# Sixteen written-out batches of an attention stage, ten of them folded into a hardware loop of five passes

## The chip, the cores and the metric

The kernel runs on one core of a Trainium2 chip. A core has five engines with an instruction queue each: TensorE (PE in the profile, with its weight loads as PEld), VectorE (DVE), ScalarE (ACT), GpSimd (POOL) and SyncE (SP), which here only starts transfers. Each engine reads its own program in order; they meet through semaphores. The metric is the device time of one execution in microseconds (us), lower is better; a time is the median of several runs.

## The reference, cut to what matters

The input is 16 sequences ("batches") of 512 tokens with 128 channels. Four layers follow one another, each with a residual sum and a layer norm. The third one is the one that the change touches:

```python
x = _layernorm(x + _L0_attn_ref(x, ...))      # stage 1, attention_one
x = _layernorm(x + _L0_ffn_ref(x, ...))       # stage 2, experts "b"
x = _layernorm(x + _L1_attn_ref(x, ...))      # stage 3, attention_two
x = _layernorm(x + _L1_ffn_ref(x, ...))       # stages 4 and 5, experts "d" and finish
# in _L1_attn_ref, for each of 16 heads of a batch:
logits = jnp.einsum('bihd,bjhd->bhij', q, k) * scale + pos_bias[None]
attn = jax.nn.softmax(logits, axis=-1)
out = jnp.einsum('bhij,bjhd->bihd', attn, v).reshape(B, S, D)
```

## The kernel before, in words

The kernel is written by hand on the level of the five queues: each stage has one program per engine, every wait and every signal is in the source, and nothing reorders them. So the order of the work is the order of the code.

Stage 3 (`attention_two`, the stretch from about 825 to 1970 us) treats the 16 batches one after another. A batch has 16 heads in 4 groups and 4 blocks of 128 tokens, which makes 64 tiles of 128x512 scores. The work of a batch is laid out in 32 slots with two tiles each. In a slot PE writes the scores of two tiles that lie 32 tiles ahead (`scores`, into `c_s`), the scores turned round of two tiles of now (`below`, `c_u`), adds the position bias and the row maxima to them (`biased`, 8 small matmuls from `spread_line`), and multiplies earlier tiles by the values (`values`, `c_o`). DVE finds the row maxima of two tiles (`tops`, a fused add and maximum, `c_sums`), ACT takes the exponentials of two (`exps`, `c_pT`). Into fixed slots `others` puts the rest: the maxima of a group are turned by PE (`tops_turn`), rounded by ACT (`tops_high`) and DVE (`tops_low`, `c_mT`), sent by SP to memory and back as rows of `spread_line` (`tops` of SP), since `biased` needs them; the output of a group is turned and normed; the tail of the last batch (output projection, layer norm, choice of an expert, `route_*`) and the front of the batch after next (`front_*`: residual sum, norm, q, k, v) fill up the slots. POOL splits q and k into parts, takes the powers for the norms, gathers and scatters.

A wait names a semaphore and the count that it must have reached. The count is worked out from the batch's number, for instance `ALL * s.b + n + 1`. `Step` carries the batch's number `b`, its half `b // 2` and its parity, which picks one of two buffers. `Own` counts the operations of DVE (and of POOL's `split`) that a later one of the same engine has to wait for. Where `s.b` is a Python number, every count is a constant in the instruction. Where the code stands in a hardware loop (`Fori`), `s.b` is an expression of the loop's register, and the counts are registers that REGISTER_ALU instructions (ALU_OP and FUSED_REGOPS in the trace) fill before the instruction that waits. `Own.enter` and `Own.leave` give such a loop the number of signals of a pass.

`bodies` (L1243 to L1246) runs the body of stage 3 for all 16 batches, written out. The other stages already are loops of this sort with a few steps written out before and after: stage 1 (`loop` at L261 ff., back branch at L272) has five passes of two batches, stages 2 and 4 (L897) five passes of four blocks, stage 5 (L2035) three passes of four batches.

Of the kernel before, what the change touches and what calls it, by code (L numbers as in the profile page):

```python
# [20 lines left out]
NB, N, W = 16, 512, 128  # L21
# [20 lines left out]
ROUND = 12582912.0  # L42
LIMIT = 20.0
A_OWN = 42
E_OWN = 36

# [18 lines left out]
def at(b, mod=2):  # L66
    return Step(b, b // mod, b % mod, mod)

def steps(i, first, mod=2):  # L70

    return [Step(i * mod + (first + j), i + first // mod, j, mod) for j in range(mod)]

def need(eng, sem, n):

    if not (isinstance(n, int) and n <= 0):
        eng.wait_ge(sem, n)

def apart(eng, passed):

    eng.sem_inc(passed, 1)
# [91 lines left out]
def clear_spare(eng, name, io, done):  # L176
    eng.dma_start(io[name][bass.ds(SPARE, GROUP), :].rearrange("(p t) w -> p (t w)", t=T), io["zeros"]).then_inc(done, 16)

def attention_one(nc, g, keep):  # L180
# [9 lines left out]
    with ExitStack() as ctx:  # L190
# [73 lines left out]
        def loop(eng, step, own=None, first=-1):  # L264
# [7 lines left out]
            with eng.Fori(0, NB // 2 - 3) as i:  # L272
                if own:
                    own.enter(i, A_OWN)
                for s in steps(i, 6):
# [838 lines left out]
def attention_two(nc, g, keep):  # L1114
# [22 lines left out]
    def sem(name):  # L1137
        return g.sem(f"c_{name}")

    with ExitStack() as ctx:  # L1140
# [58 lines left out]
        def split(s, eng, engine, ops):  # L1199

            for w in range(2):
                eng.wait_ge(sem("qk_taken"), 2 * s.b + w + 1)
                need(eng, sem(f"parts_out{w}"), 16 * s.b)
                for a in range(PARTS - 1):
                    apart(eng, sem("split_passed"))
                    ops.did(engine.tensor_copy(parts[w][:, a], qk[:, w]))
                    ops.wait()
                    dst = qk[:, w] if a == 0 else parts[w][:, 2]
                    ins = engine.tensor_tensor(dst, qk[:, w], parts[w][:, a], ALU.subtract)
                    if a == 0:  # L1210
                        ops.did(ins)
                        ops.wait()
                    else:
                        ins.then_inc(sem("parts_ready"), 1)
# [23 lines left out]
            def __init__(self, tail, nxt, front):  # L1238
                self.tail, self.nxt, self.front = tail, nxt, front

        def bodies(body):

            for b in range(NB):  # L1243
                body(at(b), Flags(b > 0, b < NB - 1, b < NB - 2))

        with nc.Block() as block:  # L1246

            @block.sync
            def _(sp):
# [53 lines left out]
                def store(s):  # L1303
                    sp.wait_ge(sem("x3_ready"), s.b + 1)
                    sp.dma_start(io["x3_d"][bass.ds(s.b, 1)].rearrange("o p t w -> p (o t) w"), x3[:]
                                 ).then_inc(sem("x3_out"), 16)
# [31 lines left out]
                    stack(at(0), j)  # L1338
                tops(at(0), 0)
                clear_spare(sp, "zs_d", io, sem("spare_clear"))  # L1340
                bodies(body)
                store(at(NB - 1))
                sp.wait_ge(sem("x3_out"), 16 * NB)
                sp.wait_ge(sem("spare_clear"), 16)
# [2 lines left out]
            @block.gpsimd  # L1347
            def _(pool):
                def gather(s):
                    need(pool, sem("x2_ready"), s.b)  # L1350
                    need(pool, sem("y_in"), 16 * T * s.b)
                    apart(pool, sem("pool_passed"))
                    nc.gpsimd.tensor_copy(rows[:], keep.rows[:, bass.ds(T * s.b, T)]).then_inc(sem("rows_ready"), 1)
                    pool.wait_ge(sem("rows_ready"), s.b + 1)
                    apart(pool, sem("pool_passed"))
                    for t in range(T):
                        pool.indirect_dma_start(
                            out=yb[:, t, :], out_offset=None, in_=io["ys_d"],
                            in_offset=bass.IndirectOffsetOnAxis(ap=rows[:, t:t + 1], axis=0)
                        ).then_inc(sem("y_in"), 16)  # L1360

                def tail_power(s):
                    pool.wait_ge(sem("var_ready"), s.b + 1)
                    nc.gpsimd.tensor_tensor(rstd[:], ve[:], keep.minus_half[:], ALU.pow).then_inc(sem("rstd_ready"), 1)  # L1364

                def front_power(s):
                    pool.wait_ge(sem("front_var_ready"), s.b + 1)
                    nc.gpsimd.tensor_tensor(front_rstd[:], front_ve[:], keep.minus_half[:], ALU.pow).then_inc(sem("front_rstd_ready"), 1)

                def scatter(s):  # L1370
                    pool.wait_ge(sem("slot_ready"), s.b + 1)
                    pool.wait_ge(sem("rows_clear"), 16 * (s.b + 1))
                    apart(pool, sem("pool_passed"))
                    for t in range(T):
                        pool.indirect_dma_start(  # L1375
                            out=io["zs_d"], out_offset=bass.IndirectOffsetOnAxis(ap=slot[:, t:t + 1], axis=0),
                            in_=xs[:, t, :], in_offset=None).then_inc(sem("scat"), 16)

                def selector():
                    pool.wait_ge(sem("pick_in"), 16)  # L1380
                    nc.gpsimd.tensor_copy(pick[:], pick_f[:]).then_inc(sem("pick_ready"), 1)

                def body(s, on):

                    if on.front:
                        gather(s.ahead().ahead())
                    if on.tail:
                        tail_power(s.back())
                    if on.front:
                        front_power(s.ahead().ahead())  # L1390
                    if on.tail:
                        scatter(s.back())
                    if on.front:
                        split(s.ahead().ahead(), pool, nc.gpsimd, ops)

                ops = Own(pool, sem("pool_own"))
                gather(at(0))
                for k in range(2):
                    nc.gpsimd.memset(vst[k][:], 1.0).then_inc(sem("vst_ones"), 1)
                front_power(at(0))  # L1400
                gather(at(1))
                selector()
                front_power(at(1))
                split(at(1), pool, nc.gpsimd, ops)
                bodies(body)
                tail_power(at(NB - 1))
                scatter(at(NB - 1))
                pool.wait_ge(sem("scat"), 16 * T * NB)

            @block.tensor  # L1410
            def _(pe):
# [191 lines left out]
                for n in range(2 * LEAD):  # L1603
                    scores(at(0), n)
                    if n == TILES + 2:
                        pe.wait_ge(sem("qk_taken"), 4)
                        tops_turn(at(0), 0)
                pe.wait_ge(sem("pick_ready"), 1)
                bodies(body)
                s = at(NB - 1)  # L1610
                values(s, SETS - 1, 0)
                values(s, SETS - 1, 1)
# [10 lines left out]
            def _(act):  # L1623
# [6 lines left out]
                def tops_high(s, j):  # L1630
                    act.wait_ge(sem("m_ps"), group_of(s, j) + 1)
                    need(act, sem("m_out"), 16 * group_of(s, j))
                    nc.scalar.copy(mT[:, 0, :], mT_ps).then_inc(sem("m_high"), 1)
# [78 lines left out]
                front_qk(at(1), 0)  # L1712
                front_qk(at(1), 1)
                tops_high(at(0), 0)
                bodies(body)
                s = at(NB - 1)
                out_copy(s, GROUPS - 1)
                tail_turn(s)
# [4 lines left out]
            def _(dve):  # L1723
                v = nc.vector
                own = Own(dve, sem("own"), sem("dve_passed"))
# [58 lines left out]
                def tops_low(s, j):  # L1784
                    dve.wait_ge(sem("m_high"), group_of(s, j) + 1)
                    v.tensor_tensor(mT[:, 1, :], mT_ps, mT[:, 0, :], ALU.subtract).then_inc(sem("m_ready"), 1)
# [97 lines left out]
                def early(s, p, on):  # L1884

                    if on.tail and p == 10:
                        tail_sum(s.back())
                    if on.tail and p == 18:
                        route_tops(s.back())
                    if p == 29:  # L1890
                        out_norm(s, 2)
# [59 lines left out]
                def body(s, on):  # L1951
                    for p in range(SLOTS):
                        early(s, p, on)
                        u = 2 * (p + LEAD)
                        if u < ALL:
                            tops(s, u)
                            tops(s, u + 1)
                        elif on.nxt:
                            tops(s.ahead(), u - ALL)
                            tops(s.ahead(), u - ALL + 1)  # L1960
                        others(s, p, on)
# [14 lines left out]
                for n in range(2 * LEAD):  # L1976
                    tops(at(0), n)
                    if n == TILES + 4:
                        tops_low(at(0), 0)
                bodies(body)  # L1980
                s = at(NB - 1)
                out_norm(s, GROUPS - 1)
                tail_sum(s)
# [14 lines left out]
def finish(nc, g, keep):  # L1998
# [10 lines left out]
    with ExitStack() as ctx:  # L2009
# [21 lines left out]
        def loop(eng, step, own=None):  # L2031
# [3 lines left out]
            with eng.Fori(0, NB // 4 - 1) as i:  # L2035
                if own:
                    own.enter(i, E_OWN)
                for s in steps(i, 4, 4):
# [265 lines left out]
```

## Time and profile before

| | |
|---|---|
| time, median of 3 runs | 2266.63 us (2265.67 to 2270.51) |
| the profiled execution | 2270.51 us, of which the trace's span is 2268.7 us |
| mean granted TensorE clock | 0.925 |
| PE busy, DVE busy, ACT busy, POOL busy | 82%, 65%, 47%, 35% of the span |
| stage 3 | about 825 to 1970 us |
| ten middle batches (3 to 12) of stage 3 | 728.9 us |

The page of the profile gives busy time by engine, the span in 40 slices, the DMA queues and the costliest groups of instructions. The time of the profiled execution is 1.8 us more than its span, and it was the slowest of the three runs shown, 3.9 us (0.17%) above their median.
### The profile page before, as it was taken

How to read it: one execution, taken by the hardware profiler on the slowest of the kernel's cores; microseconds unless marked ns; L12 is line 12 of the kernel's file. 1: busy time of each engine (PE TensorE's matmuls, PEld its weight loads, DVE VectorE, ACT ScalarE, POOL GpSimd, SP SyncE). 2: the span in 40 equal slices, each digit the busy share in tenths (PEclk: the TensorE clock that was granted, in tenths of full speed). 3: DMA queues.
4: the chain of work that ended last, by engine and by line, in shares of the span. 5: the costliest groups of instructions: out<-in, count | busy, mean ns of one | idle time of the engine just before them, and what ended most of it. 6: DMA issues, size and time to landing. Idle time of an engine off the chain costs nothing. (4 is left out here: it accounts for less than half of the span.)

```text
span 2268.7 us, 46879 instructions
## 1 busy us (share of the span) xinstructions
PE 1857.9 (82%) x15436; PEld 953.6 (42%) x15436; DVE 1481.3 (65%) x4594; ACT 1076.7 (47%) x2723; POOL 800.9 (35%) x811
## 2 busy tenths in 40 slices
PE   8477878777568588898898988988888999679896
PEld 6255556555446323333333333333333333246554
DVE  6268878887521376786778777786677777233277
ACT  3355655556123235555555555555555565323221
POOL 4458888888510212122221222122221220100166
PEclk9689999999789779999999999999999999889999
DMA  3553322332168323332333234332333332144333
GB/s 110 161 186 107 108 87 89 110 107 96 35 190 242 113 78 108 94 114 74 110 98 111 70 110 116 95 114 72 109 95 113 86 97 82 59 134 163 127 98 98
DMA packets 147093, 247.66 MB, mean 109 GB/s; under 512 B 20628, under 2 KB 49316, under 8 KB 146356
## 3 DMA queue, kind: packets, MB, share of 16 engines
q1 hardware_dynamic: 137828, 220.80, 31.7%
q0 software_dynamic: 9072, 24.41, 3.9%
q8 instruction: 105, 1.72, 0.3%
q14 instruction: 88, 0.72, 0.1%
HBM read 198.16 MB, written 121.96 MB: 141 GB/s over the span
## 5 line engine op out<-in xcount | busy, mean ns | idle before, releaser
L1781 DVE CUSTOM_DVE_ANT_0 c_sums<-c_s,bias 128x512 f32<-128x512 f32 x1024 | 663.5, 686 | 249.1 <-PE c_s L1419 176.5
L1628 ACT ACTIVATE c_pT<-c_u 128x512 f32<-128x512 f32 x1024 | 571.7, 596 | 510.7 <-PE c_u L1437 425.6
L1437 PE MATMUL c_u<-spread_line,c_pick 128*32 128x512 bf16 x4096 | 325.1, 395 | 38.5 <-DMA spread_line<-tops_d 38.4
L1451 PE MATMUL c_o<-c_pT,c_vst 128*32 128x256 f32 x4096 | 319.5, 389 | 14.5 <-ACT c_pT L1628 11.3
L1419 PE MATMUL c_s<-c_kst,c_qst 64*128 64x512 bf16 x1024 | 242.5, 402 | 23.5 <-DVE c_tops L1781 18.7
L1427 PE MATMUL c_u<-c_qst,c_kst 64*128 64x512 bf16 x1024 | 227.9, 388 | 25.3 <-issue 12.7
L521 ACT ACTIVATE v<-a_bank,gain 128x64 f32<-128x64 f32 x768 | 165.7, 344 | 54.4 <-DVE vp L735 54.3
L1451 PEld LDWEIGHTS c_o<-c_pT,c_vst 128*32 128x32 f32 x4096 | 122.3, 112 | 139.0 <-issue 30.4
L1375 POOL DMA_INDIRECT zs_d<-c_xs,c_slot x64 | 63.2, 988 | 303.9 <-DMA zs_d<-in_zeros 255.1
L387 PE MATMUL a_bank<-wv,xT 128*128 128x512 f32 x256 | 154.6, 691 | 18.9 <-ACT v L521 14.4
L1437 PEld LDWEIGHTS c_u<-spread_line,c_pick 128*32 128x32 bf16 x4096 | 62.1, 95 | 240.8 <-issue 191.7
L588 POOL TENSOR_TENSOR q<-q,vp 128x1024 f32<-128x1024 f32 x48 | 125.0, 2603 | 104.7 <-DVE vp L735 103.6
L1419 PEld LDWEIGHTS c_s<-c_kst,c_qst 64*128 64x128 bf16 x1024 | 59.1, 93 | 214.8 <-DVE c_tops L1781 104.5
L599 POOL TENSOR_TENSOR s<-q,v 128x1024 f32<-128x1024 f32 x48 | 143.0, 2979 | 0.2
L529 ACT COPY oT<-a_bank 128x512 f32<-128x512 f32 x128 | 69.5, 586 | 148.4 <-PE a_bank L408 148.3
L735 DVE TENSOR_TENSOR vp<-a_bank,ez 128x512 f32<-128x512 f32 x96 | 64.9, 687 | 102.1 <-PE a_bank L387 100.3
L416 PEld LDWEIGHTS a_bank<-wo,oT 128*128 128x128 f32 x1024 | 123.8, 195 | 14.3 <-issue 14.3
L416 PE MATMUL a_bank<-wo,oT 128*128 128x128 f32 x1024 | 126.2, 277 | 0.0
L751 DVE TENSOR_TENSOR o<-o,r 128x1024 f32<-128x1024 f32 x64 | 124.3, 1961 | 0.0
L2075 POOL DMA_INDIRECT e_routed<-us_d,rows x64 | 62.8, 981 | 171.9 <-POOLq L2191 154.3
L408 PE MATMUL a_bank<-ident,o 128*128 128x128 f32 x512 | 79.8, 306 | 52.9 <-DVE o L751 52.2
L1364 POOL TENSOR_TENSOR c_rstd<-c_ve,minus_half 128x4 f32<-128x4 f32 x16 | 16.7, 1045 | 278.6 <-DVE c_ve L1750 278.6
(263 smaller groups left out, 2900.3 us busy)
## 6 DMA issues: line engine op xcount, KB each, us to landing
xs_d<-in_zeros SPq DMA_DIRECT2D x16, 2048.0 KB
zs_d<-in_zeros SPq DMA_DIRECT2D x16, 2048.0 KB
spread_line<-tops_d SPq DMA_DIRECT2D x256, 64.0 KB
parts_d<-c_parts SPq DMA_DIRECT2D x32, 384.0 KB
c_kst<-parts_d SPq DMA_DIRECT2D x256, 48.0 KB
c_qst<-parts_d SPq DMA_DIRECT2D x256, 48.0 KB
d_w<-in_wd SPq DMA_DIRECT2D x24, 384.0 KB
b_w<-in_wb SPq DMA_DIRECT2D x24, 321.0 KB
```

Of the source, the lines that this page charges most:

```text
L387: nc.tensor.matmul(v_ps[h][:], xT[s.par][:, t, :], wv[:, 512 * h:512 * h + 512], start=True, stop=True).then_inc(sem("v_ready"), 1)
L416: mm = nc.tensor.matmul(y_ps[:, t * W:(t + 1) * W], oT[t % 2][:, k, :], wo[:, k, :], start=(k == 0), stop=(k == HA // P - 1))
L521: ins = nc.scalar.activation(dst[:, h * A:(h + 1) * A], v_ps[half][:, k * A:(k + 1) * A], ACT.Copy, scale=gain[s.par][:, t, h:h + 1])
L588: nc.gpsimd.tensor_tensor(q[:, t, :], q[:, t - 1, :], vp[t % 2][:], ALU.add).then_inc(sem("q_ready"), 1)
L599: nc.gpsimd.tensor_tensor(s1[s.par][:, t, :], q[:, t - 1, :], v2[t % 2][:], ALU.add).then_inc(sem("s1_ready"), 1)
L751: v.tensor_tensor(heads(o[t % 2][:]), heads(o[t % 2][:]), r[s.par][:, t, :].unsqueeze(2).to_broadcast([P, H, A]), ALU.mult).then_inc(sem(" ...
L1419: nc.tensor.matmul(s_ps[bank_of(n)][:], qst[rows_of(h), h // 2, t * P:(t + 1) * P], kst[rows_of(h), h // 2, :], start=True, stop=True).the ...
L1427: nc.tensor.matmul(u_ps[bank_of(n)][:], kst[rows_of(h), h // 2, c * P:(c + 1) * P], qst[rows_of(h), h // 2, :], start=True, stop=False, sk ...
L1437: mm = nc.tensor.matmul(u_ps[bank_of(n)][ARRAY * k:ARRAY * (k + 1), :].rearrange("k (t q) -> k t q", t=T), pick[:, c, k, :], line[:, G * j ...
L1451: mm = nc.tensor.matmul(o_ps[ARRAY * i:ARRAY * (i + 1), half * 2 * P:(half + 1) * 2 * P], vst[s.par][:, c, f:f + ARRAY], pT[r % 2][:, i, h ...
L1628: nc.scalar.activation(pT[n // G % 2][:, n % G, :], u_ps[bank_of(n)][:], ACT.Exp).then_inc(sem("exp_done"), 1)
L1781: v.tensor_tensor_reduce(sums[n % 2][:], s_ps[bank_of(n)][:], bias, 1.0, -3.0e38, ALU.add, ALU.max, top_s[j % 2][:, k:k + 1]).then_inc(sem ...
```

## The change

`bodies` now writes out the first three batches and the last three, and runs batches 3 to 12 in a hardware loop of five passes with two batches each, on each of the five engines. DVE and POOL tell their `Own` counters how many signals a pass has (84 and 12); the other three have no such counter in the body. The order of the work within a batch, the buffers and the waits are the same.

```diff
+C_OWN = 84
+C_POOL = 12
@@
-        def bodies(body):
-
-            for b in range(NB):
-                body(at(b), Flags(b > 0, b < NB - 1, b < NB - 2))
+        def bodies(eng, body, own=None, per=0):
+
+            for k in range(3):
+                body(at(k), Flags(k > 0, True, True))
+            with eng.Fori(0, (NB - 6) // 2) as i:
+                if own:
+                    own.enter(i, per)
+                for s in steps(i, 4):
+                    body(s.back(), Flags(True, True, True))
+            if own:
+                own.leave((NB - 6) // 2)
+            body(at(NB - 3), Flags(True, True, True))
+            body(at(NB - 2), Flags(True, True, False))
+            body(at(NB - 1), Flags(True, False, False))
@@
-                bodies(body)
+                bodies(sp, body)
@@
-                bodies(body)
+                bodies(pool, body, ops, C_POOL)
@@
-                bodies(body)
+                bodies(pe, body)
@@
-                bodies(body)
+                bodies(act, body)
@@
-                bodies(body)
+                bodies(dve, body, own, C_OWN)
```

On PE, at the seam between batch 2 and batch 3, this stands in the queue before (MATMUL rows name the result and its operands):

```order
L1437 MATMUL c_u<-spread_line,c_pick 32x512 x8
L1451 MATMUL c_o<-c_pT,c_vst 32x256 x4
L1477 MATMUL c_misc<-c_xT,c_wkk 128x512
L1419 MATMUL c_s<-c_kst,c_qst 128x512 x2
L1427 MATMUL c_u<-c_qst,c_kst 128x512 x2
L1437 MATMUL c_u<-spread_line,c_pick 32x512 x8
```

and this in the changed kernel, where the loop begins (ISA rows are fused register instructions or waits by themselves):

```order
L1489 MATMUL c_misc<-c_xT,c_wkk 128x512
L1247 UNCONDITIONAL_BRANCH
L1247 ISA
L80 ISA
L1431 MATMUL c_s<-c_kst,c_qst 128x512
L80 REGISTER_ALU
L1431 MATMUL c_s<-c_kst,c_qst 128x512
L80 REGISTER_ALU
L1439 MATMUL c_u<-c_qst,c_kst 128x512 x2
L1446 REGISTER_ALU
L1449 MATMUL c_u<-spread_line,c_pick 32x512 x8
```

The matmuls are the same and stand in the same order; register instructions have come between them, 186 in a pass of two batches on PE (12 of them fused ones).

At the end of the pass PE has the register that counts the passes, and the branch back:

```order
L1449 MATMUL c_u<-spread_line,c_pick 32x512 x8
L1463 MATMUL c_o<-c_pT,c_vst 32x256 x4
L1488 ISA
L1489 MATMUL c_misc<-c_xT,c_wkk 128x512
L1247 REGISTER_ALU
L1247 COMPARE_AND_BRANCH
L1431 MATMUL c_s<-c_kst,c_qst 128x512 x2
```

The branch is taken four times; the last row is what follows after the fifth pass. One fused register instruction (L1488) has taken a place ahead of the last matmul of the batch.

On SP, where the maxima of a group go to memory and back (`tops`), the changed kernel has in the loop:

```order
L1298 ISA
L80 REGISTER_ALU
L1302 DMA tops_d<-c_mT 16x256
L1304 ISA
L80 REGISTER_ALU
L1312 DMA spread_line<-tops_d 8x4x1024 x4
```

where before only the five transfers stood with their waits. In a pass of two batches DVE has 206 register instructions (one or two ahead of each `tops`), ACT 187, SP 47, POOL 30.

## Rows read from the trace of the kernel before

**Rows 1.** The page: span, busy time by engine, instruction queues, two transfers
```profile
span 2268.7 us, 46879 instructions
PE 1857.9 (82%) x15436; PEld 953.6 (42%) x15436; DVE 1481.3 (65%) x4594; ACT 1076.7 (47%) x2723; POOL 800.9 (35%) x811
...
q8 instruction: 105, 1.72, 0.3%
q14 instruction: 88, 0.72, 0.1%
...
x_d<-c_x SPq DMA_DIRECT2D x16, 256.0 KB, 2.0
```

**Rows 2.** Windows, batches 3, 9, 10, 12 of stage 3, sum of 3 to 12
```profile
core 0: us, PE busy (x) PEld busy (x) DVE busy (x) ACT busy (x) POOL busy (x), PEclk, DMA share, GB/s
1036.20:1109.70 73.50, 65.66 (x710) 24.71 (x706) 54.24 (x202) 40.24 (x82) 17.06 (x19) 0.95 0.35 98
...
1471.20:1541.80 70.60, 62.57 (x712) 23.92 (x708) 54.11 (x202) 40.25 (x83) 17.05 (x19) 1.00 0.36 102
1541.80:1618.00 76.20, 67.97 (x712) 24.82 (x708) 54.23 (x202) 40.42 (x83) 17.06 (x19) 0.91 0.33 95
...
1693.30:1765.10 71.80, 63.97 (x708) 24.37 (x704) 54.06 (x202) 40.20 (x82) 17.05 (x19) 0.98 0.36 101
sum 728.90, PE 647.32 PEld 243.81 DVE 541.59 ACT 403.09 POOL 170.57; mean PE 64.73 PEld 24.38 DVE 54.16 ACT 40.31 POOL 17.06
```

**Rows 3.** Waits, batches 3 to 12: us in total, times, longest
```profile
ACT c_pT L1628 <- PE c_u L1437: 258.9, 267, 4.8
...
DVE c_sums L1781 <- PE c_s L1419: 107.3, 112, 3.8
...
PEld c_s L1419 <- DVE c_tops L1781: 54.1, 126, 1.4
...
PEld c_u L1437 <- DMA spread_line<-tops_d: 22.6, 10, 4.0
```

**Rows 4.** Line L272, loop of stage 1: ns min/median/max, first and last start
```profile
L272 PEldq ALU_OP  x5: 32/32/32, 289.5 to 544.8; - x5
L272 PEldq COMPARE_BRANCH  x5: 76/208/235, 289.6 to 544.8; - x5
...
L272 DVEq ALU_OP  x5: 40/40/40, 290.9 to 545.8; - x5
```

**Rows 5.** DMA queues, batches 1 to 13 of stage 3 (890.6:1833.6)
```profile
q8 instruction: 73, 1.20, 0.5%
q14 instruction: 55, 0.45, 0.2%
```

**Rows 6.** DMA queues, first pass of stage 1's loop (227:291)
```profile
q8 instruction: 3, 0.05, 0.4%
q14 instruction: 4, 0.03, 0.2%
```

**Rows 7.** DMA queues, its second to fifth pass (295:560), all there are
```profile
q1 hardware_dynamic: 11748, 23.03, 25.6%
q0 software_dynamic: 1039, 2.10, 2.4%
```

**Rows 8.** Timeline, from batch 5 to batch 6: start, us, what
```profile
1250.38 0.61 PE L1437 MATMUL c_u<-spread_line,c_pick 128*32 128x512 bf16 x8
...
1251.06 0.69 DVE L1781 CUSTOM_DVE_ANT_0 c_sums<-c_s,bias 128x512 f32<-128x512 f32 x1
...
1251.80 0.60 ACT L1628 ACTIVATE c_pT<-c_u 128x512 f32<-128x512 f32 x1
...
1252.06 1.10 PE L1477 MATMUL c_misc<-c_xT,c_wkk 128*128 128x512 f32 x2 [0.63 <-ACT c_qk L1649]
...
1253.09 0.39 PE L1419 MATMUL c_s<-c_kst,c_qst 64*128 64x512 bf16 x2
...
1253.65 0.69 DVE L1781 CUSTOM_DVE_ANT_0 c_sums<-c_s,bias 128x512 f32<-128x512 f32 x1 [1.89 <-issue]
...
1254.07 0.60 ACT L1628 ACTIVATE c_pT<-c_u 128x512 f32<-128x512 f32 x1 [1.67 <-PE c_u L1437]
```

**Rows 9.** Lines L1498 and L1500, 1286 to 1290 us: a wait and its matmuls
```profile
L1498 PEldq EVENT_SEMAPHORE  x1: 51/51/51, 1288.5 to 1288.5; - x1
...
L1500 PE MATMUL c_misc<-ident,c_x x4: 272/273/331, 1289.5 to 1289.9; 128*128 128x128 f32 x4
```

**Rows 10.** Timeline of DVE: chained small operations in stage 3, written out
```profile
1232.26 0.57 DVE L1869 TENSOR_TENSOR c_runs<-c_misc,c_runs 128x8 f32<-128x8 f32 x3
```

**Rows 11.** The same in stage 1, in its loop
```profile
307.26 0.56 DVE L785 TENSOR_TENSOR runs<-a_bank,runs 128x8 f32<-128x8 f32 x3
```

## The prediction

> **What bounds the kernel now.** I read the page first, then the windows of the ten batches that the change folds, their waits, and the register and branch rows of a loop that is there already. The page shows a span of 2268.7 us in which PE is busy for 82%, DVE for 65% and ACT for 47% [rows 1]. The reader is to see that no engine is full, and to go on to the stretch that changes. Batches 3 to 12 of stage 3 take 728.9 us, 72.9 each; PE is busy for 64.7 of them, DVE for 54.2, ACT for 40.3 [rows 2]. PE sets the pace: ACT waits for PE's c_u for 258.9 us of the ten batches and DVE for PE's c_s for 107.3 us, while PE waits for DVE's maxima for 54.1 us and, once in each batch, for the bias rows that SP sends to memory and back, 22.6 us in ten waits [rows 3]. The batches differ with the granted clock: 70.6 us at 1.00, 76.2 us at 0.91 [rows 2].
>
> The change moves no work. It can act in three ways: register instructions in each queue, a branch back four times on each engine, and the fetching of code.
>
> **Register instructions.** In stage 1's loop an ALU_OP takes 32 ns on PE's queue and 40 ns on DVE's [rows 4]. A pass has 186 of them on PE and 206 on DVE, so a batch has 93 and 103. With nothing hidden, a batch would pay 93 x 0.032 = 3.0 us on PE or 103 x 0.040 = 4.1 us on DVE, at most 7.1 us where both lie in one chain: 71 us in ten batches. The other end is nothing. The rows speak for the lower end, for two reasons. The queue reads ahead of its engine: a wait of PE stands at 1288.5 us and the matmuls behind it start at 1289.5 us, so the reader of the queue was 1.0 us ahead [rows 9], against at most two or three register instructions (0.1 us) between two matmuls that wait. And three chained small operations of DVE, each waiting for the one before, take 0.57 us written out in stage 3 and 0.56 us in stage 1's loop, where each has its register instruction [rows 10, 11]. What hides them is thus the engine's running work; the cover is gone where the queue stood still in a wait and the engine ran dry.
>
> Such places are few. On SP the way of the maxima to memory and back gets two register instructions that are read only after a wait has ended (ahead of the second wait of each half). I take 0.04 us for each, DVE's figure, plus as much for reading it: 0.15 us for a group. PE ends one wait in a batch on this way, so it costs 10 x 0.15 = 1.5 us. On PE itself and on DVE I allow one such place each of 0.1 us in a batch (DVE's slot counts go to an address that is now a register, and PE waits for them in slot 26): 10 x 0.2 = 2 us. On ACT, with 40.3 us busy of 72.9, and on POOL, with 17.1, they cost nothing; PE's pace hides them. Together 3.5 us; bounds 0 and 71, and I stay near the lower one, since rows 9 to 11 are at the very operations.
>
> **The branch and the code.** A branch takes PE's queue 208 ns, at most 235 [rows 4]; with the register instructions at the top of the body some 0.3 us. What comes after it depends on whether the code at the target is still there. Over thirteen batches PE's code came in 73 packets of 16 KB, 5.6 a batch, and that of the four other engines in 55 packets of 8 KB, 4.2 a batch [rows 5]. So a pass of two batches is 11.2 packets on PE, over 180 KB, with the new register instructions on top. In stage 1 the first pass of the loop fetched 3 packets for PE and 4 for the others [rows 6], and the later passes fetched none at all in 265 us: the trace lists two queues, neither of them an instruction queue [rows 7]. That loop was kept whole. Whether one of 11 packets is kept, no row shows. I expect that it is not, and that PE has to fetch at each of four branches.
>
> The price of a fetch, T: a transfer of 256 KB over 16 DMA engines, 16 KB for each, lands 2.0 us after its issue [rows 1]. The instruction packets of PE kept an engine for 0.3% of 16 x 2268.7 us, 109 us for 105 packets, or 1.04 us each [rows 1]. So T lies between 1.0 and 2.0, and with the branch's 0.3 I take 2.3 us. Against it stands the cover. PE's first matmul of the next batch starts at 1253.09 us; the last work of the old one starts at 1252.06 us, so 1.0 us is covered for sure. Before, the wait for ACT that ends there stood as an instruction by itself; in the loop a register instruction has taken its place and the wait is the matmul's own, so the queue can read on to the branch while the slot's c_u matmuls run, from 1250.38 us on: then 2.7 us are covered. DVE starts its last tile at 1251.06 and the next at 1253.65 us, ACT its last at 1251.80 and the next at 1254.07 us, so they have 2.6 and 2.3 us [rows 8]. What PE shows is 2.3 - 1.0 = 1.3 us at the most likely T, and nothing if the queue is 2.7 us ahead. I take the middle, 0.65 us, four times: 2.6 us. Bounds: 0, and 4 x 3.3 = 13 us if two packets come one after the other (T = 4.3) with 1.0 us covered.
>
> The Trainium skill ("Runtime: NRT & Kernel Launch", section on instruction fetch mechanics) says that code is read ahead only in sequence, and that a taken branch to a page that is no longer held has to wait for a DMA fetch, so that full unrolling is preferred where possible. Stage 1's loop doesn't contradict it, as its target was held; for the body here the rule speaks for the open refetch among the rivals below.
>
> Fewer packets bring nothing: all of PE's code used 0.5% of the DMA engines [rows 5], and the bias rows that PE waits for come after 1 to 2 us in any case.
>
> **The sum.** 3.5 + 2.6 = 6.1 us over the profiled execution's 2270.5 us would be 2276.6 us. That execution was the slowest of three, 3.9 us above their median, so I put the same 6.1 us on the median: 2266.6 + 6.1 = 2272.7, say 2272.5 us, its own range 2268 to 2279.
>
> **The rivals.**
>
> *Nothing that can be measured.* The four branches lie under 2.7 us of cover and the register instructions under the matmuls. For it speaks that stage 1's loop shows no loss in its chains [rows 10, 11]; against it that its body is four times shorter. Time: 2266.6 + 0 to 3, some 2268 us.
>
> *The refetch stands open.* The target isn't held, more than one packet must come before the queue goes on, and PE runs dry; the wait of 3.3 us then lets the clock fall as well (batches differ by 5.6 us between 1.00 and 0.91 [rows 2], of which I allow 1 us a branch). Place: the four branches. Price: 4 x (3.3 + 1) = 17 us. It decides from T above 2.7 us on. Time: 2284 us.
>
> *The registers come through.* In slots where PE has no wait of its own the queue is the limit, not the array, and a third of PE's 3.0 us a batch shows: ten batches, 10 us, and with the branches' 2.6 and DVE's share (a quarter of 4.1, 10 us) 23 us. Against it: the 1.0 us of lead [rows 9]. Time: 2290 us.
>
> *Faster.* With the waits at other places, the clock falls less often. If all ten batches ran at the pace of the best (70.6 us), they would take 706 instead of 728.9 us; a third of that, 7.6 us, less the 2.6, gives 5 us of gain and 2261.6 us. For it: PE's separate waits become fewer, as some go into register instructions or the matmuls themselves. Against it: the waits in a batch come from the order of the work, and that stays. It decides if the falls of the clock move, of which no row tells.
>
> **How the numbers follow.** Two kernels of this kind can be told apart from 0.2% on, 4.5 us. Forecast 0.36, nothing measurable 0.31, refetch open 0.15, registers 0.06, faster 0.12. The forecast's centre lies 6 us over the median with 4 us to either side: two thirds of it are slower, one third is within. The second case is nearly all within, with 0.03 in faster. So slower 0.24 + 0.21 + 0.01 = 0.46, faster 0.11 + 0.02 = 0.13, within 0.41. The range leaves out most of the registers' case below its own price and half of the faster one: 2262 to 2286 us.
>
> **What would show it.** In the profile of the changed kernel: batches 3 to 12 at 73 to 74 us, and COMPARE_BRANCH rows of the new loop four times at some 0.2 us on PE. The instruction queues tell the refetch: with packets in each pass the code isn't held, with none it is. The gap between the last c_misc matmul of an odd pass's end and the next c_s, 1.03 us from start to start now, is the exposed stall: 1.0 means fully covered, 2.3 the likeliest T with no more cover than is sure, 4 and more the open refetch. The DVE chain of three stays at 0.57 us if registers are hidden. I am wrong if a pass loses more than 2 us at places away from the branch, or if the ten batches come out shorter than now.

## The result

The changed kernel takes 2305.4 us (median of 4 runs, 2293.9 to 2314.5), the kernel before 2267.8 us in the runs beside it (2265.7 to 2270.5). The ratio on record is 1.0157, a little under the quotient of these medians, with a 95% interval from 1.0122 to 1.0194: it is slower by some 36 us. The forecast was 2272.5 us and its range ended at 2286 us. It was wrong.

The page of the changed kernel, span and queues (packets, MB, share of 16 engines' span):

```profile
span 2306.9 us, 49879 instructions
PE 1875.7 (81%) x15436; PEld 958.0 (42%) x15436; DVE 1487.1 (64%) x4594; ACT 1078.0 (47%) x2723; POOL 804.0 (35%) x811
q8 instruction: 117, 1.92, 0.4%
q14 instruction: 112, 0.92, 0.1%
```

Busy shares stand where they stood, and code came in 12 packets more for PE and 24 more for the other engines than in [rows 1]. The windows of batches 3 to 12, with the same columns as [rows 2]:

```profile
1035.60:1112.20 76.60, 66.49 (x712) 24.88 (x708) 54.77 (x202) 40.33 (x83) 17.02 (x19) 0.93 0.35 95
1112.20:1192.10 79.90, 67.47 (x708) 24.76 (x704) 55.25 (x204) 40.43 (x83) 18.82 (x21) 0.92 0.35 95
...
1343.60:1416.10 72.50, 64.46 (x712) 24.47 (x708) 54.32 (x202) 40.43 (x83) 15.34 (x17) 0.98 0.36 97
...
sum 764.30, PE 659.88 PEld 246.93 DVE 544.89 ACT 403.31 POOL 170.69; mean PE 65.99 PEld 24.69 DVE 54.49 ACT 40.33 POOL 17.07
```

The ten batches take 764.3 us in place of 728.9 [rows 2]. That is 35.4 of the 38.2 us by which the spans of the two profiled executions differ, so the loss lies inside the loop. Cutting each batch at ACT's exponentials (a batch has 32 slots of two) shows where, in us over ten batches:

| slots of a batch | before | after | difference |
|---|---|---|---|
| 0 to 2 | 49.9 | 53.0 | 3.1 |
| 3 to 7 | 123.9 | 128.0 | 4.1 |
| 8 to 21 | 288.0 | 289.8 | 1.8 |
| 22 to 29 | 202.9 | 215.1 | 12.2 |
| 30, 31 | 64.2 | 78.4 | 14.2 |

The last line is the branch. The branch rows of PE's queue in the new loop (ns min/median/max, first and last start):

```profile
L1247 PEldq COMPARE_BRANCH  x5: 83/3735/3921, 1186.5 to 1797.9; - x5
```

The fifth, which leaves the loop, takes 83 ns. The four that are taken take 3.45 to 3.92 us, where [rows 4] had 208 ns. The same place in the timeline (start, us, what, and in brackets the idle time before it), to be laid beside [rows 8]:

```profile
1185.50 0.69 DVE L1793 CUSTOM_DVE_ANT_0 c_sums<-c_s,bias 128x512 f32<-128x512 f32 x1
1186.24 0.60 ACT L1640 ACTIVATE c_pT<-c_u 128x512 f32<-128x512 f32 x1
1186.41 1.13 PE L1489 MATMUL c_misc<-c_xT,c_wkk 128*128 128x512 f32 x2 [0.54 <-ACT c_qk L1661]
1190.24 0.75 PE L1431 MATMUL c_s<-c_kst,c_qst 64*128 64x512 bf16 x2 [2.70 <-issue]
...
1191.11 0.69 DVE L1793 CUSTOM_DVE_ANT_0 c_sums<-c_s,bias 128x512 f32<-128x512 f32 x1 [4.92 <-PE c_s L1431]
...
1192.09 0.60 ACT L1640 ACTIVATE c_pT<-c_u 128x512 f32<-128x512 f32 x1 [5.25 <-PE c_u L1449]
```

From the last c_misc matmuls to the next c_s it is 3.83 us from start to start, in place of 1.03; behind the three other branches it is 4.11, 4.25 and 4.29 us. PE waits for nothing but its own queue ("issue"), and DVE and ACT wait for PE. What is moved meanwhile, from 1186.4 to 1193 us:

```profile
q8 instruction: 2, 0.03, 2.3%
q14 instruction: 4, 0.03, 2.0%
```

And the windows of slots 30 and 31, of slots 0 to 2 behind them, of slots 8 to 21 and of slots 22 to 29 (us, PE busy, granted clock, DMA share, GB/s), first before:

```profile
1175.51:1181.92 6.41, 5.43 (x50) 0.99 0.08 21
1181.92:1186.92 5.00, 4.96 (x69) 1.00 0.25 76
1198.77:1227.50 28.73, 27.01 (x322) 1.00 0.20 56
1227.50:1247.65 20.15, 17.00 (x180) 0.92 0.58 172
```

and after:

```profile
1182.10:1192.09 9.99, 6.13 (x48) 0.91 0.18 46
1192.09:1197.76 5.67, 5.67 (x67) 0.86 0.24 73
1209.81:1238.78 28.97, 27.10 (x322) 1.00 0.21 57
1238.78:1259.55 20.77, 17.04 (x181) 0.92 0.57 166
```

The seam is 3.6 us longer. In the three slots behind it the granted clock is 0.86 (between the levels of 1.2 and 2.4 GHz), after a stretch in which PE stood idle, and they take 5.67 us in place of 4.86 in the loop's other batches. Over the four seams slots 30 and 31 lost 14.2 us (12.4 of them in the gap from c_misc to c_s) and slots 0 to 2 4.4 us: 18.6 us together, some 4.6 for each branch. The third and fourth lines differ at an equal clock, by 0.24 and 0.6 us. The 0.24 us stand in eight of the ten batches, and in batch 3 too, ahead of which no branch is taken: that loss has nothing to do with the seam.

### The profile page after: what moved, and what is told of

It is laid out like the page before. It is cut to its first block and busy times, and to the rows that moved or that the text cites. A ratio compares the mean times of both kernels' runs of the same rounds, so it can differ in the third digit from the quotient of the medians.

```text
span 2306.9 us, 49879 instructions
## 1 busy us (share of the span) xinstructions
PE 1875.7 (81%) x15436; PEld 958.0 (42%) x15436; DVE 1487.1 (64%) x4594; ACT 1078.0 (47%) x2723; POOL 804.0 (35%) x811
## 5 line engine op out<-in xcount | busy, mean ns | idle before, releaser
L1463 PE MATMUL c_o<-c_pT,c_vst 128*32 128x256 f32 x4096 | 325.6, 394 | 12.6 <-ACT c_pT L1640 8.6
```

Of the source, the lines that this page charges most:

```text
L1463: mm = nc.tensor.matmul(o_ps[ARRAY * i:ARRAY * (i + 1), half * 2 * P:(half + 1) * 2 * P], vst[s.par][:, c, f:f + ARRAY], pT[r % 2][:, i, h ...
```

## The experiments

Where a run has a time, its ratio is to runs of the kernel before on the same chip in the same set; us are the ratio less 1, times 2267. Brackets hold the 95% interval. What is said of slots is read from the one profiled execution of each run.

### Which engine's loop, and branch or registers

e1 writes PE's batches out again, e2 keeps only PE's loop:

```diff
-        def bodies(eng, body, own=None, per=0):
+        def bodies(eng, body, own=None, per=0, loop=True):
+            if not loop:
+                for b in range(NB):
+                    body(at(b), Flags(b > 0, b < NB - 1, b < NB - 2))
+                return
...
-                bodies(pe, body)
+                bodies(pe, body, loop=False)
```

> PE's ten batches are written out as before; the four other engines keep the loop. Theory A (PE's queue waits for its code at each of four branches, 3.5 to 3.9 us, and the clock is low for 6 us after it, 18.5 us together; the rest, 17 us, is register instructions and later falls of the clock): the four stalls go, DVE's refetch (its queue goes on 2.8 to 3.1 us after its branch, with 2.6 us of cover) shows for 0.3 us each, so 2272 to 2286 us. Rival C (the code of DVE and ACT is what is late, PE would wait for them as long): 2290 us or more. Rival B (the register instructions carry most of the loss, on all engines): about 2295 us.

Measured: 1.0136 (1.0094 to 1.0178), 31 us. At 2299 us it lies 13 us above theory A's range, near B's figure. PE's stalls are gone (slots 30 and 31 take 6.5 us in each batch), and most of the loss is still there.

> Only PE loops; the four other engines are written out as before. Theory A: four stalls stay, 18.5 us, and PE's register instructions with them, so 2286 to 2298 us. Rival C: near 2275 us, as no code of DVE and ACT is fetched again. Rival B: 2280 us, PE having a third of the register instructions.

Measured: 1.0059 (1.0034 to 1.0084), 13 us, below A's range. Slots 30 and 31 of the four seam batches take 9.2 to 10.4 us, and slots 8 to 21 are back at 28.7 us in eight batches of ten. So PE's loop costs its seams and no more.

e3 keeps all register instructions and takes the branch away:

```diff
-            with eng.Fori(0, (NB - 6) // 2) as i:
+            for k in range((NB - 6) // 2):
+                reg = eng.alloc_register(f"c_pass{k}")
+                eng.reg_mov(reg, k)
+                i = eng.snap(reg, min_val=0, max_val=4)
```

> All engines have the register instructions of the loop in all ten batches, but the five passes are written out one after the other with the pass number moved into a register, so that no branch is taken. Theory A: 2305 less 18.5, some 2286 us (2280 to 2292), and no slot 31 longer than 3.3 us. Rival B: 2300 us. If the register instructions are hidden after all and every other loss follows from the four stalls: 2268 to 2272 us.

Measured: 1.0104 (1.0063 to 1.0144), 24 us. No slot 31 is over 3.3 us. The time, 2292 us, lies between the two theories: what comes with the registers (the register instructions and the changed forms of the waits, which this run doesn't separate) is over half of the loss, and that it was hidden is refuted. The amount of code is an unlikely reason: in the ten batches the other engines fetch 41 packets before the change, 57 in e3 and 37 in e4 below, whose losses can't be told apart.

e4 keeps the loop and puts a prefetch hint at the top of each body:

```diff
-            with eng.Fori(0, (NB - 6) // 2) as i:
+            with nc.Fori(0, (NB - 6) // 2, engines=[eng.engine], hint_back_edge=True) as i:
```

> The loop of the changed kernel with one branch prefetch hint at the top of each engine's body, which names the closing branch as likely taken. Theory A: if the hint has the target's code fetched ahead, the four stalls go, and the time is that of the run with registers and no branch, some 2286 us; if it acts only on the packet that comes after, the four stalls stay and the time is 2305 us. Rival B: 2300 us either way.

Measured: 1.0082 (1.0054 to 1.0110), 19 us, or 17 us less than the changed kernel's 36; the four stalls had been put at 18.6. PE's queue in e4:

```profile
L1247 PEldq BRANCH_PREFETCH_HINT  x5: 31/36/50, 1031.4 to 1625.7; - x5
L1247 PEldq COMPARE_BRANCH  x5: 88/357/372, 1181.1 to 1772.9; - x5
```

and the seam:

```profile
1180.98 1.12 PE L1489 MATMUL c_misc<-c_xT,c_wkk 128*128 128x512 f32 x2 [0.54 <-ACT c_qk L1661]
1182.04 0.39 PE L1431 MATMUL c_s<-c_kst,c_qst 64*128 64x512 bf16 x2
```

The branch takes 0.36 us and c_s starts 1.06 us after c_misc, as before the change. So the stall was late code: with the same body, registers and branch, it goes when the target is fetched ahead. The order of e3 and e4 isn't told apart, as their intervals overlap.

### Engine by engine

> Only DVE loops; PE, ACT, SP and POOL are written out. The run with registers and no branch lost 25 us and the run with PE's loop alone 15 us, which its four stalls explain, so PE's register instructions cost nothing and some other engine's cost about 20 us. Theory D (DVE's: it has most of them, 40 ns each, in a queue that PE waits for in each slot): 2285 us or more, with the calm slots 8 to 21 of a batch at 29.0 us in place of 28.7. Rival S (SP's way of the maxima to memory and back): 2268 to 2272 us. Rival A (ACT's): 2268 to 2272 us.

Measured: 1.0073 (1.0037 to 1.0108), 17 us. Slots 8 to 21 take 29.0 us, as D said, in seven batches of ten, and 29.7 to 29.9 in three.

> Only ACT loops. Theory D: 2267 to 2270 us, calm slots 8 to 21 at 28.7 us. Rival A: 2280 us or more.

Measured: 1.0065 (1.0036 to 1.0095), 15 us, with calm slots at 28.7 us. It spoke against D, for which ACT was to cost nothing; e13 takes it up.

> Only SP and POOL loop. Theory D: 2267 to 2272 us (the prediction's 1.5 us for SP's way). Rival S: 2280 us or more, with the waits of PE for the bias rows longer than 22.6 us in ten batches.

Measured: 1.0011 (0.9986 to 1.0036), 2.5 us. Rival S falls by the time. The sign that it had named is no help: PE waits for the bias rows for 33.3 us here against 22.6 before, but also for 26.9 us in e5 and 29.4 in e6, where SP's part is as it was.

> Only PE loops, with the branch prefetch hint. If the four stalls (14 us in slots 31, 4 us of low clock after them) were all that PE's loop lost: 2282 less 18, some 2264 us (2260 to 2270), no slot 31 over 3.3 us. If PE's register instructions cost something that the spread of the run of PE's loop alone has hidden: 2272 us or more.

Measured: 0.9989 (0.9967 to 1.0011), 2.5 us less, as in the first case: with its code fetched ahead, PE's loop loses nothing that can be measured.

### Refetch and registers apart on DVE and ACT

> Only DVE loops, with the prefetch hint; the run of DVE's loop without a hint had a ratio of 1.0073 (16.5 us). Theory E (half of DVE's loss is the refetch, 0.5 us in slot 0 and 1 us in slot 4 after each of four branches, plus a low clock; the other half is 0.5 us a batch of its register instructions, in slots 14, 18 and 26): 1.003 to 1.005, 7 to 11 us. Rival R (it is all register instructions): 1.007. Rival H (all refetch): 1.001 or less. The cover in slot 0 must be back in both E and H.

Measured: 1.0052 (1.0028 to 1.0075), 12 us. Slot 0 is back at 1.5 us from the 1.9 to 2.1 that it had behind a branch in e5, so DVE's refetch did show there, by 0.3 to 0.5 us. The ratio lies at E's upper edge, and its interval holds R's figure too: how the 17 us of e5 divide isn't settled beyond that slot. In e5 the queue of DVE went on 2.8 to 3.0 us after its branch, in e9 after 0.5 to 0.6 us; from tile to tile there are 2.6 us of cover:

```profile
1195.83 0.69 DVE L1797 CUSTOM_DVE_ANT_0 c_sums<-c_s,bias 128x512 f32<-128x512 f32 x1
1196.45 0.08 DVE L1797 DVE_READ_ACCUMULATOR2_ANT c_tops<- 128x1 f32 x1
1199.10 0.69 DVE L1797 CUSTOM_DVE_ANT_0 c_sums<-c_s,bias 128x512 f32<-128x512 f32 x1 [2.57 <-PE c_s L1435]
```

From tile to tile it is 3.27 us here, 2.59 in [rows 8]. The profile puts the idle time down to PE's c_s; that the hint takes it away says that it was code. What DVE's registers cost is seen at the end of its slot counts, where PE waits in slot 26. Before the change and after it:

```profile
1381.46 0.19 DVE L1879 TENSOR_REDUCE c_slotf<-c_sel 128x4 f32<-128x32 f32 x1
1381.68 0.17 DVE L1881 COPY slots<-c_slotf 128x4 f32<-128x4 f32 x1
1381.76 0.16 DVE L1882 CAST c_slot<-c_slotf 128x4 uint32<-128x4 f32 x1
1381.83 0.42 DVE L1803 COPY c_x<-c_x 128x512 f32<-128x512 f32 x1
```

```profile
1246.92 0.19 DVE L1891 TENSOR_REDUCE c_slotf<-c_sel 128x4 f32<-128x32 f32 x1
1247.25 0.17 DVE L1893 COPY slots<-c_slotf 128x4 f32 x1
1247.33 0.16 DVE L1894 CAST c_slot<-c_slotf 128x4 uint32<-128x4 f32 x1
1247.47 0.43 DVE L1815 COPY c_x<-c_x 128x512 f32<-128x512 f32 x1
```

The copy starts 0.33 us after the reduction in place of 0.22, and the copy of c_x 0.55 in place of 0.37. Each register instruction there is short:

```profile
L1893 DVEq FUSED_REGOPS  x10: 56/56/57, 1090.7 to 1779.9; - x10
```

But it carries the wait for the reduction. The reduction ends at 1247.10 us, the register instruction runs from 1247.14 to 1247.20, and the copy starts at 1247.25: wait, register and operation come one after the other, and nothing of it is read ahead. The median slot 26 of e9, of e4 and of the changed kernel is longer than before by 0.23 or 0.24 us, slot 14 by 0.07 to 0.15, slot 18 by 0.05.

> Only ACT loops, with the prefetch hint; without it the ratio was 1.0065 (15 us), though no slot right behind the branch was longer. Theory E (ACT's refetch is covered, its loss is register instructions ahead of each exponential): again 1.005 to 1.008. Rival H (the loss is code that is late, in slots 4 to 6 of the batch behind the branch, 13.9 us there in four passes against 11 to 12): 1.002 or less.

Measured: 1.0018 (0.9995 to 1.0041), which spoke for H. But in the trace of e6 ACT's queue was back 2.6 to 2.8 us after its branch and its first instruction was due at 2.9, so there was next to nothing to gain.

> All five engines loop as in the changed kernel, but only PE has the hint. With the hint on all engines the ratio was 1.0082. If the refetch of DVE and ACT was hidden under PE's own stall in the changed kernel and comes out once that is gone, this is slower than with all hints by 8 us or more: 1.011 to 1.014, with slot 0 behind a branch 0.4 us longer. If their refetch has enough cover: 1.008.

Measured: 1.0108 (1.0086 to 1.0130), 24 us. Slot 0 behind a branch is 0.3 to 0.4 us longer than in the other batches, and DVE's queue goes on only 2.8 to 3.1 us after its branch. So late code of DVE shows in that slot once PE no longer covers it, as forecast. The time (1.011 to 1.014 was forecast) lies just below its range, and the intervals of e4 and e11 overlap, so a loss of 6 us isn't shown.

> PE's loop alone with the hint, once more and in more rounds, as it is the one version that may be faster than the kernel before: its ratio was 0.9989 (0.9967 to 1.0011). If its shorter groups (slots 22 to 29: 19.8 us a batch) are real: 0.996 to 0.999 with an interval below 1. If they are chance of the clock: 1.000.

Measured: 0.9955 (0.9932 to 0.9978), 10 us less, a hair below the first case. This version is faster than the kernel before.

### ACT again, and where PE's gain is

> ACT's loop alone without the hint, on one chip with its hinted twin. If its late code costs 10 us in spite of the cover seen in the trace: 1.005 to 1.008, against 1.002 for the twin. If the two earlier figures were chance of two chips: both near 1.004.

Measured: 1.0020 (1.0000 to 1.0039).

> ACT's loop alone with the hint. 1.000 to 1.003 if the hint matters on ACT; 1.003 to 1.006, like its twin, if not.

Measured: 1.0009 (0.9990 to 1.0028). In one set the twins can't be told apart, and the 15 us of e6 were not seen again with the same kernel: ACT's loop costs 2 to 5 us, and the intervals of e10, e13 and e14 reach down to nothing. The rest of e6's figure is put down to chance. The kernel of e8 too, in the same set as e6, has a ratio 0.3% above those of its two later sets (e12, e16). So e5 and e7, which were run in that set alone, may be too high by 0.3 to 0.45%, 7 to 10 us.

> PE alone has the loop's register instructions and its forms of waits in the ten batches, written out five times with no branch; the other engines are as before. If PE's gain with the hinted loop comes from where its waits stand (464 separate wait instructions in the whole program became 379): 0.995 to 0.998, as the hinted loop. If the gain comes from the loop (less code to fetch): 1.000. If the registers cost something on PE: over 1.002.

Measured: 1.0006 (0.9988 to 1.0024). PE's register instructions and forms of waits neither cost nor gain.

> PE's loop alone with the hint, for the third time, on one chip with the run above. 0.995 to 0.998 if the gain is real; 0.999 or more if it was chance.

Measured: 0.9960 (0.9941 to 0.9979), 2247.3 us against 2254.3. So PE's loop with the hint is faster by 0.1 to 0.45% in three sets, in two of them with the interval below 1. It isn't the registers. The profiled executions of e15 and e16 hardly differ in the ten batches, 717.1 and 716.1 us, but a wait in them does, that of PE for the bias rows (us in total, times, longest):

```profile
PEld c_u L1459 <- DMA spread_line<-tops_d: 25.9, 14, 3.8
PEld c_u L1453 <- DMA spread_line<-tops_d: 21.3, 14, 2.0
```

With PE's loop and hint alone (e8, e12, e16) this wait is 20.7 to 21.3 us, in the eleven traces with PE written out 22.6 to 33.3. Its longest single one is 2.0 to 3.1 us in the seven traces in which PE loops and 3.5 to 4.1 in the eleven others. It waits for SP, which stores the maxima and reads them back, here in slots 20 to 23 of batch 11 before the change and in e16:

```profile
1661.71 0.31 SPq L1290 DMA_DIRECT2D tops_d<-c_mT  x1
1665.03 1.31 SPq L1300 DMA_DIRECT2D spread_line<-tops_d  x4
```

```profile
1646.61 0.31 SPq L1306 DMA_DIRECT2D tops_d<-c_mT  x1
1648.09 1.31 SPq L1316 DMA_DIRECT2D spread_line<-tops_d  x4
```

From the store to the reading back it is 3.3 us in the first and 1.5 us in the second. In the first a packet of PE's code starts 0.8 us after the store and takes 1.3 us; in the second there is none. Over all 18 traces, of the 540 stores in slots 3 to 21 of the ten batches 99 have such a packet start 0.2 to 1.7 us behind them, and there the way takes 3.05 us in the median; it is 1.49 us for the 441 others. The kernel before has nine of them, e15 seven, e12 none and e16 two. So in the loop PE's packets seldom meet the maxima's way, and PE waits 4.6 us less for the bias rows in e16 than in e15. That this is the gain is likely but not shown: no run moved the packets alone.

## Why the prediction was wrong

The side was right in its largest chance (slower, 0.46); the size was off by 33 us. Step by step:

**That PE would fetch at each of four branches**: right. The trace has the packets, and e4 shows that fetching ahead ends the stall. The Trainium skill ("Runtime: NRT & Kernel Launch", section on instruction fetch mechanics) says that such a branch waits for a DMA fetch before execution goes on; here that was 3.45 to 3.92 us on PE.

**Its price and its cover**: wrong in both halves. T was taken as 2.3 us from the time of one transfer (bounds 1.0 to 4.3). In the trace the packet leaves 0.9 to 1.5 us after the branch, takes 1.0 to 1.2 us, and 1.4 to 1.6 us more go by before the next instruction. A fetch is more than its transfer. The cover was taken at the middle of 1.0 and 2.7 us, on the argument that the queue could read on to the branch while c_u ran. It could not: PE's branch was read at 1186.50 us, 0.1 us after the wait of the last c_misc matmuls (1186.41) was over. The wait had moved into the matmul's own weight load, and the queue stands behind it all the same. So the lower cover, 1.0 us, was the true one, and 2.6 us became 14.2. The low clock behind a stall, 1.1 us each, stood only in the rival that left the refetch open: 17 us there, 18.6 measured. That rival had the place and nearly the price; its chance of 0.15 was too little, as the rule and the body of 11 packets spoke for it. Its time, 2284 us, was 21 us short all the same, by the registers.

**Register instructions, 3.5 us**: the step that failed most. Without branch or stall they cost 24 us with the forms of waits that come with them (e3), or 19 (e4, which has the branches too). The parts: PE nothing (e15, 1 us, from -3 to 5), SP and POOL 2.5 us (e7, from -3 to 8; 1.5 was forecast for SP), ACT 2 to 4 (e14, e10, both down to nothing), DVE 12 (e9, from 6 to 17). The argument was that the queue reads ahead [rows 9] and that DVE's chain of three takes 0.57 us in a loop as well [rows 10, 11]. The chain still takes 0.57 us in the changed kernel. But a register instruction that itself carries the wait stands in the chain, and those rows held none. One such place of 0.1 us a batch was allowed on DVE. The runs show slots 26, 14 and 18, 0.4 us a batch or 4 us in all. Where the remaining 8 us of DVE's lie isn't shown: in the profiled execution of e9 the ten batches take 731.0 us, only 2.1 more than in that of the kernel before (which was not taken beside it), slots 3 to 21 being 5.8 us longer and slots 22 to 29 3.6 us shorter.

**The rival of the registers, 2290 us**: the nearest number for registers alone, with the wrong mechanism: it had PE's queue as the limit, where PE's part was nothing.

**The faster rival**: its direction holds for PE alone with its late code removed (e12, e16), but e15 shows that fewer separate waits are not the reason.

**"Fewer packets bring nothing"**: right for their number (65 of PE's in the ten batches of e16, 59 in e15), wrong in its reason, that they use 0.5% of the DMA engines. It counts where one falls: behind the store of the maxima a packet goes with a way that is longer by 1.6 us, and PE waits for the bias rows (e15, e16).

**Signs named ahead**: batches of 73 to 74 us (76.4 measured) and branches of 0.2 us (3.45 to 3.92) failed. The gap of 4 and more, named as the sign of the open refetch, came true at three seams (4.11 to 4.29 us), and the first has 3.83. The chain of three at 0.57 us was named as the sign that registers are hidden: it stayed, and they weren't. "A pass loses more than 2 us away from the branch" came true: 35.4 less 18.6 over five passes is 3.4.

What stays open: whether PE's gain with the hint comes from its packets alone, where 8 of DVE's 12 us lie, and why the set of e5 to e8 was high. A loop on PE alone, with the hint, is the version to keep of those run.

## What to carry to other kernels

A loop whose body its engine doesn't keep pays a refetch at each branch back (on PE a body of 3 packets was kept and one of over 11 was not; nothing between them was run). Take the price from branch to next instruction, not from the transfer, and count the cover from the end of the last wait ahead of the branch, as the branch was read only then. A prefetch hint at the top of the body removed the stall here. Register instructions cost nothing measurable where the queue is ahead, and stand in the chain where they carry the wait of an operation that others wait for: look in the compiled order for these before pricing the rest at nothing, engine by engine. And look where the packets of code fall beside a short transfer that an engine waits for.

## What the runs showed of the hardware

- A taken branch on PE without its target at hand: 3.45 to 3.92 us; with the hint 0.36 us; with a target that is held 0.21 us [rows 4].
- One engine's refetch can hide under another's stall: DVE's late code costs 0.3 to 0.5 us in slot 0 when DVE loops alone (e5), but in the changed kernel DVE waits 4.9 us for PE at that place, longer than for its own code.
- A packet of PE's code that starts 0.2 to 1.7 us after the store of the maxima goes with a way of 3.05 us in the median, in place of 1.49 us.
- Within one kernel, time goes with the clock: fitted over the runs of the kernel before, 13.5 to 18.5 us for 0.01 of mean granted clock, in each of four sets. Slots 3 to 7 of a batch show it (kernel before, changed kernel, e3, e9): 11.0 to 12.1 us at a granted clock of 1.00, 13.2 to 14.7 at 0.87 or 0.88, 14.8 to 15.0 at 0.77. Three batches of ten are below 1.00 before the change, five after it, seven in e3, six in e9, one in e15 and one in e16. That a tenth of a us in a chain comes out as several us through such falls would fit; no run shows it.
